# Last token's query from the raw column, its values as a column, own probabilities in fp32 with one eviction, scale in the exponentials, new instruction order

## Chip, cores and metric

The program runs on all 8 NeuronCores of one Trainium2 chip, each core taking one half (128 tokens) of one of the 4 sequences. No data passes between cores. The metric is the device time in microseconds of the slowest core.

## What is computed

Input is x (4 x 256 x 256) with a context of 64 values per token. Layer 0 is an adjacency attention (sigmoid of scores that are among the top 76 of 256), a norm, and a mixture of 16 experts with the 4 best of each token. Layer 1, which the change touches, is a causal attention over keys and values made of the context, followed by a recurrent FFN. Cut to what matters:

```python
# x2: output of layer 0, with its residual
qh = (layernorm(x2) @ Wq.T) as 16 heads of 16
k, v = split(context @ Wkv_expand.T)
attn = softmax(where(causal, qh @ kh.T / 4, min))
x3 = x2 + (attn @ vh) @ Wout.T
xf = layernorm(x3)
thought = (layernorm(xf) * in_gamma + in_beta)[last token] @ agg_w + agg_b
for _ in range(4):
    t = layernorm(thought) * pn_gamma + pn_beta
    thought = thought + gelu(t @ d1_w + d1_b) @ d2_w + d2_b
out = x3 + layernorm(xf + sigmoid(xf @ gate_w + gate_b) * (thought @ bc_w + bc_b)) * out_gamma + out_beta
```

So each core needs the last token of its sequence (one column) as well as its own 128. The column goes through a long chain of small steps, the own tokens through fewer and larger ones, and they meet at the broadcast.

## The kernel before

All is written in blocks, one for each engine, with semaphores between them; an engine runs its instructions in the order of the text. Features lie on partitions, in KT = 2 tiles of 128; a token is a column, column 0 being the last token (TC = 129). Products that must be precise at low cost are split: each fp32 operand becomes a high and a low fp16 part, and three products (`three()`) are summed. Weights are scaled by WS = 64. The first 75 us hold layer 0: context products, top-k on VectorE, norm, router, and the loop over 16 experts (`gate_up`, `down`), with evictions on VectorE and ScalarE and the split of the later weights (`chunk`) between them. The SP queue loads everything, in order.

Behind the experts the order of each engine is a list written by hand in `orders()`: names such as `turn.3` call the function of that name with that number. The stages there are:

- `norm_mean`, `norm_squares`, `norm_variance` and `norm_spread` normalize x2 for all 129 columns; `keep_warm` issues spare 512-column matmuls between them. A block of 60 small matmuls (L531) sums the weights times norm gammas, evicted by `norm_constants`.
- The last token: `last_norm`, `last_query` (product with wq, L690, and a query spread over 16 heads by a mask), `last_scores` (16 x 256, L661), `last_max`, `last_exps`, `last_turn` (transposes, with a copy), `last_values` (16 x 257 in fp32, L673), `last_column`, `last_project`, `last_x3`. `land` writes a column, its square and its product with gamma, each in two fp16 parts (L1184 to L1191). `normed` then forms low weights (L700), sums of the column and of its squares with fp16 ones (L720) and high weights (L707). `variance` turns the sums into a variance and POOL's `chain_power` (L982) raises it to -1/2; `centered` applies the mean. This is used in `aggregate` (which makes "thought") and in `first.0` to `first.3`. `gelu` and `second.k` close a round.
- The own tokens: `own_norm`, `own_q`, then 8 pairs of heads: `masks` and `scores` (512 columns a pair, in batches of three pairs and in six banks), `maxima` (a maximum, L1266, and a bias with log PS, L1267), `exps` (two of 256 columns, L870), `turn` (four fp32 transposes a pair, L589), whose eviction is done twice: ScalarE writes the fp16 high part (L879) and VectorE the low part (L1271). `values` (L602) multiplies: 2 heads x 6 terms of fp16, 17 columns each (16 values and a one for the sum). `attended` divides, `own_turn`, `own_x3`, `own_norm_out`, `own_norm_turn` and `gates` follow; `broadcast` multiplies the last column with bc_w.

The order on TensorE from the turns on is: turn.0 turn.1 turn.2 values.0 turn.3 first.0 values.1 turn.4 turn.5 values.2 turn.6 second.0 values.3 values.4 values.5 turn.7 first.1 values.6 values.7 second.1 own_turn first.2 own_x3 second.2 first.3 own_norm_turn gates second.3 broadcast.

The values product, for one pair:

```python
for hd in (2 * j, 2 * j + 1):
    terms = three(2)
    for n, (kt, vp, pp) in enumerate(terms):
        mm = pe.matmul(bank[4][:, hd * VW:(hd + 1) * VW], pT[:, pp, hd, kt, :], vals[:, vp, kt, hd * VW:(hd + 1) * VW],
                       start=(n == 0), stop=(n == len(terms) - 1))
```

Of the kernel before, what the change touches and what calls it, by code (L numbers as in the profile page):

```python
# [14 lines left out]
F16 = mybir.dt.float16  # L15
# [6 lines left out]
P = 128  # L22
NB = 4
SEQ = 256
D = 256
# [22 lines left out]
PS = 1024.0  # L48
FIRST_CHUNK = 5
KEYS_AT = FIRST_SPLIT + NSPLIT + 1  # L50
# [4 lines left out]
PACK = {"identsel": TC, "othersel": TC, "mask": SEQ, "parity": 2, "hmask2": KT * NH, "headrows": D, "pick": NE, "rbias": NE,  # L55
# [16 lines left out]
def orders():  # L72
# [4 lines left out]
            "own_spread last_query masks.0 last_scores own_q last_turn last_values scores.0 masks.1 scores.1 last_column "  # L77
# [6 lines left out]
        "dve": (  # L84
            "last_norm norm_constants last_query own_norm last_max last_turn own_q last_values maxima.0 maxima.1 maxima.2 "
# [4 lines left out]
        "pool": (  # L90
            "power.1 power.2 power.3 power.4 own_power.0 x3_beta power.5 "),
# [8 lines left out]
def chip_program(nc, a):  # L100
    with ExitStack() as ctx:
# [55 lines left out]
        val, vals = sb("val", [P, 2, D + 1]), sb("vals", [P, 2, 2, NH * VW], F16)  # L157
# [1249 lines left out]
```

## Time and profile before

| | |
|---|---|
| time, median of 3 runs | 126.31 us (126.16 to 127.69) |
| the profiled execution's own time | 126.65 us |
| span of its slowest core, first to last instruction | 124.6 us (121.8 to 124.6 over the cores) |
| mean granted TensorE clock, slowest core | 0.871 of full (0.865 to 0.901 over the cores) |
| TensorE busy | 109.3 us, 88% |
| VectorE busy | 86.9 us, 70% |
| ScalarE busy | 62.9 us, 50% |
| POOL busy | 31.0 us, 25% |

PE is TensorE (its matmuls) and PEld its weight loads, DVE is VectorE, ACT ScalarE, POOL GpSimd. Times are microseconds from the first instruction. A matmul on fp32 operands is issued as two records, a transpose as one. The clock is 1.00 at 2.4 GHz and 0.50 at 1.2 GHz. Neighbouring instructions of one line are merged into one row with their count. A matmul's end is modelled, so what a group costs in a full queue is read from start to start.

### The profile page before, as it was taken

Reading aid. Unit: us, or ns where it says so; the run is one execution under the profiler, and the core shown is the slowest. Engines: PE = TensorE matmul, PEld = TensorE weight load, DVE = VectorE, ACT = ScalarE, POOL = GpSimd, SP = SyncE. Lnnn points to the kernel's source line nnn. Section 1 sums busy time; section 2 is a strip of 40 time slices with the busy share of each in tenths; the row PEclk is TensorE's granted clock in tenths of the full one; section 3 lists DMA queues with packets and bytes.
Section 4 is the critical chain, followed back from the end, with each engine's and each line's share of the span. In section 5 each row is a group of like instructions: output and inputs, shape, how many; then the busy total and the mean of one; then the engine's idle time right before and its main releaser. Section 6 shows DMA issues by size and latency. Waiting matters only on the chain.

```text
span 124.6 us, 2989 instructions; the slowest of 8 cores (121.8 to 124.6 us)
## 1 busy us (share of the span) xinstructions
PE 109.3 (88%) x1143; PEld 86.7 (70%) x1143; DVE 86.9 (70%) x311; ACT 62.9 (50%) x146; POOL 31.0 (25%) x49
## 2 busy tenths in 40 slices
PE   6899999879999998999999999979667997878920
PEld 1367835646999998999999997643266996755600
DVE  0159999273846459999977754666998787679361
ACT  4107699451987676485685582021979532101200
POOL 3102889951000149900000000200001101019011
PEclk9999999999999999999999999999985555555555
DMA  2799999999999999836540000000000000000001
GB/s 67 117 216 318 317 317 344 315 361 363 266 362 358 333 320 353 263 85 177 144 133 31 0 0 0 5 0 0 0 5 0 3 5 0 5 0 5 0 0 42
DMA packets 5071, 17.55 MB, mean 141 GB/s; under 512 B 705, under 2 KB 1025, under 8 KB 5058
## 3 DMA queue, kind: packets, MB, share of 16 engines
q1 hardware_dynamic: 5058, 17.37, 44.5%
q8 instruction: 9, 0.15, 0.6%
q14 instruction: 4, 0.03, 0.1%
HBM read 17.24 MB, written 0.13 MB: 139 GB/s over the span
## 4 chain that ended last, share of the span: by engine, by line
PE 63%; DVE 18%; issue 10%; POOL 4%; ACT 2%; POOLq 1%; DVEq 0%
PE bank L456 15%; PE bank L474 10%; PE bank L338 8%; DVE mx L1266 4%; PE bank L589 4%; PE bank L453 3%; PE bank L700 2%; PE bank L602 2%; PE bank L369 2%; PE bank L382 2%; PE bank L385 1%; PE bank L344 1%; PE bank L707 1%; DVE nb L1267 1%; DVE h L1098 1%
## 5 line engine op out<-in xcount | busy, mean ns | idle before, releaser
L456 PE MATMUL bank<-xn,slots 128*128 128x129 f32 x208 | 25.6, 276 | 0.0
L456 PEld LDWEIGHTS bank<-xn,slots 128*128 128x128 f32 x208 | 24.2, 191 | 0.0
L797 ACT ACTIVATE g<-bank,gb 128x129 f32<-128x129 f32 x32 | 10.0, 364 | 11.5 <-PE bank L456 10.8
L338 PE MATMUL bank<-ones 128*128 128x512 f16 x41 | 13.9, 483 | 1.9 <-POOL mhalf L908 1.2
L474 PE MATMUL bank<-h,slots 128*128 128x129 f32 x104 | 13.6, 278 | 0.4 <-DVE h L1098 0.4
L474 PEld LDWEIGHTS bank<-h,slots 128*128 128x128 f32 x104 | 12.4, 191 | 0.9 <-DVE h L1098 0.9
L1103 DVE SCALAR_TENSOR_TENSOR chain<-stage,chain 128x512 f16<-128x512 f32 x13 | 9.7, 762 | 3.8 <-ACT chain L834 3.8
L1082 DVE TENSOR_SCALAR u<-bank,ub 128x129 f32<-128x129 f32 x32 | 9.6, 344 | 2.6 <-PE bank L456 2.5
L982 POOL TENSOR_TENSOR crstd<-cvar,mhalf 128x1 f32<-128x1 f32 x5 | 2.7, 548 | 28.4 <-DVE cvar L1203 28.4
L338 PEld LDWEIGHTS bank<-ones 128*128 128x128 f16 x41 | 4.7, 121 | 7.3 <-issue 3.3
L925 POOL TENSOR_TENSOR slots<-slots 128x1536 f16<-128x1536 f32 x3 | 9.3, 3106 | 0.0
L870 ACT ACTIVATE slots<-bank,nb 128x256 f32<-128x256 f32 x16 | 6.5, 472 | 4.0 <-DVE nb L1267 4.0
L1090 DVE SCALAR_TENSOR_TENSOR u<-u,scB 128x258 f32<-128x258 f32 x16 | 8.0, 507 | 0.8 <-ACT scB L827 0.8
L806 ACT ACTIVATE t<-g,limit 128x258 f32<-128x258 f32 x16 | 8.2, 511 | 0.4
L959 POOL TENSOR_TENSOR rstd<-vare,mhalf 128x2 f32<-128x2 f32 x2 | 1.4, 708 | 26.8 <-DVE vare L1039 26.8
L834 ACT ACTIVATE chain<-stage 128x512 f16<-128x512 f32 x13 | 7.7, 613 | 0.0
L589 PE MATMUL bank<-pack,slots 128*128 128x128 f32 x32 | 7.5, 401 | 0.0
L1098 DVE TENSOR_TENSOR h<-t,u 128x258 f32<-128x258 f32 x16 | 7.4, 464 | 0.0
L1013 DVE MAX8 top<-scB 128x8 f32<-128x256 f32 x18 | 6.7, 412 | 0.0
L879 ACT ACTIVATE slots<-bank 128x512 f16<-128x512 f32 x8 | 4.7, 596 | 3.9 <-PE bank L589 3.9
L1017 DVE MATCH_REPLACE8 scB<-top,scB 128x256 f32<-128x256 f32 x16 | 6.4, 408 | 0.0
L966 POOL TENSOR_TENSOR hh<-h,hh 128x258 f16<-128x258 f32 x3 | 2.0, 651 | 16.1 <-ACT hh L810 16.1
(255 smaller groups left out, 212.5 us busy)
## 6 DMA issues: line engine op xcount, KB each, us to landing
slots<-in_experts SPq DMA_DIRECT2D x16, 768.0 KB, 18.9
stage<-in_chain SPq DMA_DIRECT2D x13, 256.0 KB, 3.5
pack<-in_pack SPq DMA_DIRECT2D x1, 604.0 KB, 9.0
late<-in_late SPq DMA_DIRECT2D x1, 256.0 KB
xT<-in_xT SPq DMA_DIRECT2D x1, 129.0 KB, 2.3
wkv<-in_wkv SPq DMA_DIRECT2D x1, 128.0 KB, 3.3
out_x<-slots SPq DMA_DIRECT2D x1, 128.0 KB, 1.7
ctx<-in_ctx SPq DMA_DIRECT2D x1, 96.2 KB, 2.4
```

Source lines behind the costliest of these rows:

```text
L338: pe.matmul(b[:, :], ones16[:, :], ones16[:, :].unsqueeze(1).broadcast_to([P, 4, P]), start=True, stop=True)
L456: mm = pe.matmul(o, w32(e, which, kt, m), xn[:, kt, :], start=(kt == 0), stop=(kt == KT - 1))
L474: mm = pe.matmul(o, w32(e, 2, kt, m), h[:, e % RING, kt, :], start=False, stop=(last and m == kt == KT - 1))
L589: mm = pe.transpose(turn_bank(j)[:, c:c + P], pr[:, hd, kt * P:(kt + 1) * P], ident)
L797: act.activation(g[:, e % RING, m, :], bank[e % 2][:, m * TC:(m + 1) * TC], ACT.Relu, scale=-1 / WS if split(e) else -1.0, bias=gb[:, e, m ...
L806: act.activation(t[:, e % RING], g[:, e % RING], ACT.Gelu_apprx_sigmoid, scale=-1.0, bias=limit[:, :]).then_inc(swish_done, 1)
L834: act.activation(chain16[:, 0, c], stage_chunks[:, i % NSTAGE, :], ACT.Copy, scale=WS).then_inc(chain_hi, 1)
L925: pool.tensor_tensor(w[:, WE:2 * WE], split_stage(i), w[:, 0:WE], ALU.subtract).then_inc(w_lo, 1)
L1082: dve.tensor_scalar(u[:, e % RING, m, :], bank[2 + e % 2][:, m * TC:(m + 1) * TC], ub1[:, e, m:m + 1], scale * (1 + GLIM), ALU.add, ALU.mi ...
L1090: dve.scalar_tensor_tensor(u[:, e % RING], u[:, e % RING], scale * (1 - GLIM), over(scB[:, e, :]), ALU.max, ALU.mult).then_inc(u_scored, 1)
L1098: dve.tensor_tensor(h[:, e % RING], t[:, e % RING], u[:, e % RING], ALU.mult).then_inc(h_done, 1)
L1103: dve.scalar_tensor_tensor(chain16[:, 1, c], stage_chunks[:, i % NSTAGE, :], WS, chain16[:, 0, c], ALU.mult, ALU.subtract).then_inc(chain_ ...
```

## The change

It rewrites what follows the experts, and little ahead of them. The parts:

- **Last token's query.** x2's column is written first (th, with a split in two fp16 parts) and goes through `normed("wq", ...)` as it is; sums of wq (8 matmuls with fp16 ones, ahead of it, evicted to `qsum`) take off the mean, and 1/std is multiplied in with the head mask. x2 is formed for the own 128 tokens after it. The full norm of x2 goes, and so do three groups of spare matmuls behind the experts.
- **Last token's values.** Scores are also formed with keys on partitions (`last_keys`), the maximum is subtracted by a matmul with a diagonal (`last_shift`), exponentials come out as columns in two parts, and values are summed as columns (`last_values`, 16 small matmuls). `last_column` has five linked VectorE steps and no matmul.
- **fp32 sums.** In `normed` sum and sum of squares come from one pair of fp32 matmuls with the column as weights, ahead of the low weights; `land` and `variance` lose instructions.
- **Own probabilities.** One fp32 eviction on ScalarE, no low part on VectorE; `values` are 2 heads x 2 fp32 matmuls. Values are held in fp32, and once more in fp16 for the last token.
- **Scale in the exponentials.** The own q is made of centred, not normalized tokens; 1/std comes from token statistics (`own_stats`, POOL's `own_power.0`, `own_scale`) and is the scale operand of the exponentials; the bias -max x scale is made by POOL (`shift`) instead of VectorE.
- **Order and banks.** New lists for all engines; five score banks and batches of 3, 2 and 3 pairs; the 60 weight sums move behind `last_values`.
- The constants lose `headrows` (128 KB).

The diff, cut:

```diff
-            "own_spread last_query masks.0 last_scores own_q last_turn last_values scores.0 masks.1 scores.1 last_column "
-            "last_project masks.2 scores.2 aggregate turn.0 turn.1 turn.2 values.0 turn.3 first.0 values.1 "
-            "turn.4 turn.5 values.2 turn.6 second.0 values.3 values.4 values.5 turn.7 first.1 values.6 values.7 second.1 "
-            "own_turn first.2 own_x3 second.2 first.3 own_norm_turn gates second.3 broadcast "),
+            "last_query own_mean own_turned masks.0 last_scores last_keys last_shift own_q last_values sums last_project scores.0 "
+            "masks.1 aggregate scores.1 masks.2 scores.2 turn.0 turn.1 first.0 values.0 turn.2 turn.3 values.1 turn.4 values.2 "
+            "turn.5 turn.6 values.3 values.4 second.0 turn.7 first.1 values.5 values.6 values.7 second.1 own_turn first.2 own_x3 "
+            "second.2 first.3 own_norm_turn gates second.3 broadcast "),
         "act": (
-            "last_exps own_q exps.0 exps.1 exps.2 exps.3 exps.4 exps.5 exps.6 turn.0 exps.7 turn.1 gelu_table turn.2 turn.3 "
-            "turn.4 turn.5 gelu.0 turn.6 turn.7 gelu.1 own_turn gelu.2 own_norm_turn gelu.3 gates "),
+            "own_turned own_hi last_exps own_q exps.0 exps.1 exps.2 exps.3 exps.4 turn.0 exps.5 exps.6 turn.1 turn.2 exps.7 turn.3 "
+            "turn.4 gelu_table gelu.0 turn.5 turn.6 turn.7 gelu.1 own_turn gelu.2 own_norm_turn gelu.3 gates "),
         "dve": (
-            "last_norm norm_constants last_query own_norm last_max last_turn own_q last_values maxima.0 maxima.1 maxima.2 "
-            "last_column maxima.3 maxima.4 maxima.5 last_x3 maxima.6 maxima.7 x3_variance aggregate turn.0 thought turn.1 "
-            "variance.0 first.0 turn.2 activations.0 turn.3 gelu_low.0 turn.4 turn.5 second.0 turn.6 variance.1 turn.7 "
-            "first.1 activations.1 attended gelu_low.1 second.1 own_turn variance.2 first.2 activations.2 gelu_low.2 own_x3 "
-            "second.2 own_norm_out variance.3 first.3 own_norm_turn activations.3 gelu_low.3 second.3 "),
+            "last_variance last_centered last_query own_center own_stats last_max own_lo last_low last_column own_q norm_constants "
+            "last_x3 maxima.0 maxima.1 x3_variance aggregate maxima.2 maxima.3 maxima.4 maxima.5 thought maxima.6 variance.0 "
+            "maxima.7 first.0 activations.0 gelu_low.0 second.0 variance.1 first.1 activations.1 gelu_low.1 attended second.1 "
+            "variance.2 own_turn first.2 activations.2 gelu_low.2 own_x3 second.2 own_norm_out variance.3 first.3 own_norm_turn "
+            "activations.3 gelu_low.3 second.3 "),
         "pool": (
-            "power.1 power.2 power.3 power.4 own_power.0 x3_beta power.5 "),
+            "power.1 own_power.0 own_scale shift.0 shift.1 shift.2 shift.3 shift.4 power.2 shift.5 shift.6 power.3 shift.7 power.4 "
+            "power.5 own_power.1 power.6 x3_beta "),
...
-        BATCH = 3
-        batches = [range(i, min(NP, i + BATCH)) for i in range(0, NP, BATCH)]
+        batches = [range(0, 3), range(3, 5), range(5, NP)]
 
         def scores_bank(j):
-            return bank[(0, 1, 2, 3, 5, 4, 0, 1)[j]]
+            return bank[j % 5]
 
         def turn_bank(j):
-            return bank[(2, 3, 5, 0)[j % 4]]
+            return bank[(3, 5, 0, 1)[j % 4]]
...
-            keep_warm(2)
-            norm_mean(2, x2, TC)
...
+                for n, (kt, wp) in enumerate((kt, wp) for wp in range(2) for kt in range(KT)):
+                    mm = pe.matmul(bank[5][:, 300 + m:301 + m], chain("wq", wp, kt, m), ones16[:, 0:1], start=(n == 0), stop=(n == 2 * KT - 1))
+            mm.then_inc(qsum_mm, 1)
...
-                        pe.wait_ge(xn_hi, 1)
-                    elif j == 5:
-
                         pe.wait_ge(q_ready, 1)
-                    elif j >= 6:
-
-                        pe.wait_ge(p_exp, 2 * (j - 6) + 2)
+                    elif j >= 5:
+
+                        pe.wait_ge(p_exp, 2 * (j - 5) + 2)
...
-                    terms = three(2)
-                    for n, (kt, vp, pp) in enumerate(terms):
-                        mm = pe.matmul(bank[4][:, hd * VW:(hd + 1) * VW], pT[:, pp, hd, kt, :], vals[:, vp, kt, hd * VW:(hd + 1) * VW],
-                                       start=(n == 0), stop=(n == len(terms) - 1))
+                    for kt in range(2):
+                        mm = pe.matmul(bank[4][:, hd * VW:(hd + 1) * VW], pT[:, hd, kt, :], vals[:, kt, hd * VW:(hd + 1) * VW],
+                                       start=(kt == 0), stop=(kt == 1))
...
+                    for n, (ft, kp, qp) in enumerate(three()):
+                        pe.matmul(bank[7][:, kt * NH:(kt + 1) * NH], k16[:, kp, ft, kt * P:(kt + 1) * P], qlast16[:, qp, ft, :],
+                                  start=(kt == n == 0), stop=False)
...
+                pe.matmul(bank[7][:, 0:2 * NH], one[0:NH, :].broadcast_to([NH, P]), diag[:, :].unsqueeze(1).broadcast_to([NH, 2, NH]), start=False, stop=True).then_inc(last_mm, 1)
...
+                for vp, pp in ((0, 0), (1, 0), (0, 1)):
+                    if pp:
+                        pe.wait_ge(last_lo, 1)
+                    for kt in range(2):
+                        p = pl16[:, pp, kt * NH:(kt + 1) * NH]
+                        for ft in range(KT):
+                            pe.matmul(bank[7][:, 64 + ft * NH:64 + (ft + 1) * NH], v16[:, vp, kt, ft * P:(ft + 1) * P], p, start=first, stop=False)
+                            first = False
+                        if vp == 0:
+                            mm = pe.matmul(bank[7][:, 64 + KT * NH:64 + (KT + 1) * NH], ones16[:, :], p, start=False, stop=(pp == kt == 1))
...
+                pe.wait_ge(c_th, n - (n > 1))
+                for kt in range(KT):
+                    mm = pe.matmul(bank[6][:, 300:302], cols[:, kt, 0:1].broadcast_to([P, P]), cols[:, kt, 0:2], start=(kt == 0), stop=(kt == KT - 1))
+                mm.then_inc(c_mean, 1)
+                pe.wait_ge(c_hi, n)
                 low_weights(name, 320, KT, ms, width, times_gamma)
-                pe.wait_ge(c_lo, 2 + n)
-                for i in range(2 * KT):
-                    mm = pe.matmul(bank[6][:, 300:302], ones16[:, :], parts[:, i // KT, i % KT, 0:2], start=(i == 0), stop=(i == 2 * KT - 1))
-                mm.then_inc(c_mean, 1)
+                pe.wait_ge(c_lo, n)
...
-                act.wait_ge(s_max, j + 1)
+                act.wait_ge(s_shift, j + 1)
                 for hd in (2 * j, 2 * j + 1):
-                    act.activation(pr[:, hd, :], scores_bank(j)[:, hd % 2 * SEQ:(hd % 2 + 1) * SEQ], ACT.Exp, scale=HD ** -0.5 / WS,
+                    act.activation(pr[:, hd, :], scores_bank(j)[:, hd % 2 * SEQ:(hd % 2 + 1) * SEQ], ACT.Exp, scale=pscale[:, 0:1],
...
-                act.activation(pT[:, 0, 2 * j:2 * j + 2], turn_bank(j)[:, :].rearrange("p (h k c) -> p h k c", h=2, k=2),
-                               ACT.Copy).then_inc(phi_ready, 1)
+                act.activation(pT[:, 2 * j:2 * j + 2], turn_bank(j)[:, :].rearrange("p (h k c) -> p h k c", h=2, k=2),
+                               ACT.Copy).then_inc(pt_ready, 1)
...
+            def shift(j):
+
+                two = slice(2 * j, 2 * j + 2)
+                pool.wait_ge(s_max, j + 1)
+                if j == 0:
+                    pool.wait_ge(pscale_ready, 1)
+                pool.tensor_scalar(nb[:, two], mx[:, two], pscale[:, 1:2], None, ALU.mult).then_inc(s_shift, 1)
...
+            dve.wait_ge(qsum_mm, 1)
+            dve.tensor_scalar(qsum[:, :], bank[5][:, 300:300 + KT], -D ** 0.5, None, ALU.mult)
...
+            sums_last = pairs(bank[4][:, 0:KT * TC])[:, :, 0]
+            dve.scalar_tensor_tensor(th, sums_last, 1 / WS, x1[:, :, 0], ALU.mult, ALU.add).then_inc(c_th, 1)
+            dve.scalar_tensor_tensor(parts[:, 0, :, 1], sums_last, 1 / WS, x1[:, :, 0], ALU.mult, ALU.add).then_inc(c_hi, 1)
+            columns_done[0] += 1
+            dve.wait_ge(c_hi, columns_done[0])
+            dve.tensor_tensor(parts[:, 1, :, 1], th, parts[:, 0, :, 1], ALU.subtract).then_inc(c_lo, 1)
+            dve.scalar_tensor_tensor(x2[:, :, 1:TC], pairs(bank[4][:, 0:KT * TC])[:, :, 1:TC], 1 / WS, x1[:, :, 1:TC], ALU.mult, ALU.add).then_inc(ln_x, 1)
+            dve.sem_inc(x2_ready, 1)
...
-                dve.scalar_tensor_tensor(th, src, scale, add, ALU.mult, ALU.add)
-                link("dve", dve, dve.scalar_tensor_tensor(parts[:, 0, :, 0], src, scale, add, ALU.mult, ALU.add))
-                dve.tensor_tensor(cols[:, :, 2], th, const(gamma), ALU.mult)
-                dve.tensor_tensor(parts[:, 0, :, 2], th, const(gamma), ALU.mult).then_inc(c_hi, 1)
-                columns_done[0] += 1
-                dve.tensor_tensor(cols[:, :, 1], th, th, ALU.mult)
-                link("dve", dve, dve.tensor_tensor(parts[:, 0, :, 1], th, th, ALU.mult))
-                dve.tensor_tensor(parts[:, 1], cols[:, :, :], parts[:, 0], ALU.subtract).then_inc(c_lo, 1)
...
+                dve.scalar_tensor_tensor(th, src, scale, add, ALU.mult, ALU.add).then_inc(c_th, 1)
+                columns_landed[0] += 1
+                dve.wait_ge(c_th, columns_landed[0])
+                dve.tensor_tensor(parts[:, 0, :, 1], th, const(gamma), ALU.mult).then_inc(c_hi, 1)
+                columns_done[0] += 1
+                link("dve", dve, dve.tensor_tensor(cols[:, :, 2], th, const(gamma), ALU.mult))
+                dve.tensor_tensor(parts[:, 1, :, 1], cols[:, :, 2], parts[:, 0, :, 1], ALU.subtract).then_inc(c_lo, 1)
...
-                link("dve", dve, dve.tensor_copy(cmean[:, :], bank[6][:, 300:302]))
-                link("dve", dve, dve.scalar_tensor_tensor(nvar[:, :], cmean[:, 0:1], cmean[:, 0:1], cmean[:, 1:2], ALU.mult, ALU.subtract))
-                dve.tensor_scalar(cvar[:, :], nvar[:, :], -factor * WS ** 2, eps * WS ** 2, ALU.mult, ALU.add).then_inc(c_var, 1)
...
+                link("dve", dve, dve.tensor_scalar(nvar[:, :], bank[6][:, 301:302], bank[6][:, 301:302], bank[6][:, 300:301], ALU.mult, ALU.subtract))
+                dve.tensor_scalar(cvar[:, :], nvar[:, :], -factor * WS ** 2 / D, eps * WS ** 2, ALU.mult, ALU.add).then_inc(c_var, 1)
...
+                dve.wait_ge(last_mm, 3)
+                link("dve", dve, dve.reciprocal(rl[:, :], bank[7][:, 64 + KT * NH:64 + (KT + 1) * NH]))
+                link("dve", dve, dve.scalar_tensor_tensor(wm[:, :, :], pairs(const("hmask2")), 1 / WS / D, over(rl[:, :]), ALU.mult, ALU.mult))
+                link("dve", dve, dve.tensor_tensor(ol[:, :, :], pairs(bank[7][:, 64:64 + KT * NH]), wm[:, :, :], ALU.mult))
+                link("dve", dve, dve.tensor_reduce(lastcol[:, :], ol[:, :, :], AXX, ALU.add))
+                split_column(lastcol[:, :])
...
-                link("dve", dve, dve.tensor_reduce(mx[:, two], pairs(scores_bank(j)[:, :], 2), AXX, ALU.max))
-                dve.tensor_scalar(nb[:, two], mx[:, two], -HD ** -0.5 / WS, math.log(PS), ALU.mult, ALU.add).then_inc(s_max, 1)
-
-            def lows_turned(j):
-                dve.wait_ge(phi_ready, j + 1)
-                dve.tensor_tensor(pT[:, 1, 2 * j:2 * j + 2], turn_bank(j)[:, :].rearrange("p (h k c) -> p h k c", h=2, k=2),
-                                  pT[:, 0, 2 * j:2 * j + 2], ALU.subtract).then_inc(plo_ready, 1)
```

## Rows read from the trace of the kernel before

**Rows 1.** Busy time and granted clock by stretches, core 0.
```profile
core 0: us, PE busy (x) PEld busy (x) DVE busy (x) ACT busy (x) POOL busy (x), PEclk, DMA share, GB/s
88.00:92.00 4.00, 2.20 (x33) 1.08 (x34) 3.76 (x18) 3.57 (x9) 0.00 (x0) 1.00 0.00 0
...
93.00:100.00 7.00, 6.28 (x93) 5.76 (x92) 5.39 (x25) 5.67 (x12) 1.10 (x2) 0.50 0.00 1
```

**Rows 2.** Instructions in order: start, us, engine, line; the last token's query.
```profile
75.48 0.43 DVE L1138 SCALAR_TENSOR_TENSOR x<-bank,x 128x258 f32<-128x258 f32 x1 [1.95 <-PE bank L474]
...
77.61 1.54 PE L531 MATMUL bank<-norm,chain 128*128 128x2 f16 x56
...
80.01 0.45 PE L690 MATMUL bank<-part,chain 128*128 128x1 f16 x12
...
80.89 0.19 DVE L1161 TENSOR_TENSOR qlast<-qlast 128x32 f16<-128x32 f32 x1
```

**Rows 3.** The same view, from the first own scores to thought.
```profile
84.92 0.82 PE L573 MATMUL bank<-slots,q 32*128 32x512 f16 x9
...
86.58 0.69 DVE L1266 TENSOR_REDUCE mx<-bank 128x2 f32<-128x512 f32 x1
86.70 2.43 ACT L870 ACTIVATE slots<-bank,nb 128x256 f32<-128x256 f32 x6 [3.13 <-DVE nb L1267]
...
90.82 0.15 DVE L1184 SCALAR_TENSOR_TENSOR cols<-bank,cen 128x2 f32<-128x2 f32 x1
...
91.93 2.23 PE L589 MATMUL bank<-pack,slots 128*128 128x128 f32 x12
...
94.73 0.21 DVE L1184 SCALAR_TENSOR_TENSOR cols<-y,crstd,bsum 128x2 f32<-128x2 f32 x1
```

**Rows 4.** The same view, last values and the round behind them.
```profile
105.25 0.49 PE L602 MATMUL bank<-vals,slots 128*128 128x17 f16 x12 [0.61 <-DVE slots L1271]
...
107.46 0.16 DVE L1184 SCALAR_TENSOR_TENSOR cols<-y,thb 128x2 f32<-128x2 f32 x1
...
109.43 0.54 POOL L982 TENSOR_TENSOR crstd<-cvar,mhalf 128x1 f32<-128x1 f32 x1 [4.29 <-DVE cvar L1203]
...
110.07 0.23 DVE L1230 SCALAR_TENSOR_TENSOR a<-y,crstd,bsum 128x8 f32<-128x8 f32 x1 [0.30 <-POOL crstd L982]
...
114.93 1.46 PE L648 MATMUL bank<-chain,slots 128*128 128x256 f16 x6
```

**Rows 5.** The same view, prices of small products, transposes and spare matmuls.
```profile
13.69 0.99 PE L392 MATMUL bank<-sq,onesD 128*128 128x1 f32 x4
14.55 0.99 PE L395 MATMUL bank<-onesD,xT 128*128 128x1 f32 x4
15.40 5.28 PE L338 MATMUL bank<-ones 128*128 128x512 f16 x12
...
20.89 1.89 PE L338 MATMUL bank<-ones 128*128 128x512 f16 x8
...
29.50 1.06 PE L433 MATMUL bank<-pack,xn 128*128 128x16 f32 x8 [0.15 <-DVE xn L1051]
30.41 2.03 PE L456 MATMUL bank<-xn,slots 128*128 128x129 f32 x16
...
97.43 1.95 PE L589 MATMUL bank<-pack,slots 128*128 128x128 f32 x8
...
99.17 0.52 PE L602 MATMUL bank<-vals,slots 128*128 128x17 f16 x12
...
101.32 1.11 PE L602 MATMUL bank<-vals,slots 128*128 128x17 f16 x36
```

**Rows 6.** Core 3, instructions in order, then busy time and clock by stretches.
```profile
94.69 0.64 PE L589 MATMUL bank<-pack,slots 128*128 128x128 f32 x4
95.17 0.54 PE L700 MATMUL bank<-parts,chain 128*128 128x1 f16 x16
...
94.00:95.00 1.00, 0.88 (x17) 0.63 (x16) 0.96 (x7) 0.98 (x3) 0.00 (x0) 0.83 0.00 0
...
101.00:102.00 1.00, 1.00 (x40) 0.96 (x37) 0.90 (x6) 0.45 (x1) 0.00 (x0) 0.58 0.00 0
```

More of the change, by code:

```diff
@@ L512, in _ @@
                     down(e - LAG)
[L515 to L516 removed]
+            pe.wait_ge(chain_lo, 1)
             for m in range(KT):
[L519 to L533 removed]
@@ L534, in _, with sums @@
-            mm.then_inc(norm_mm, 1)
-            keep_warm(2)
+                for n, (kt, wp) in enumerate((kt, wp) for wp in range(2) for kt in range(KT)):
+                    mm = pe.matmul(bank[5][:, 300 + m:301 + m], chain("wq", wp, kt, m), ones16[:, 0:1], start=(n == 0), stop=(n == 2 * KT - 1))
+            mm.then_inc(qsum_mm, 1)
+            def sums():
+                pe.wait_ge(chain_lo, NCHUNK)
+                pe.wait_ge(norm16_ready, 1)
+                pe.wait_ge(cen_ready, 1)
+                at = 400
+                for name, ms, width, v in (("d1", HT, HID, 2), ("agg", KT, D, 0)):
+                    for m in range(ms):
+                        terms = three()
+                        for n, (kt, wp, xp) in enumerate(terms):
+                            mm = pe.matmul(bank[5][:, at:at + 2], chain(name, wp, kt, m, width), norm16[:, xp, v:v + 2, kt],
+                                           start=(n == 0), stop=(n == len(terms) - 1))
+                        at += 2
+                mm.then_inc(norm_mm, 1)
@@ new lines, in own_mean, with own_turned @@
+            def own_mean():
+                pe.wait_ge(x2_ready, 1)
+                pe.wait_ge(ln_x, 2)
+                for kt in range(KT):
+                    mm = pe.matmul(bank[5][:, 0:P], onesD[:, :], x2[:, kt, 1:TC], start=(kt == 0), stop=(kt == KT - 1))
+                mm.then_inc(own_mean_mm, 1)
+            def own_turned():
+                for m in range(KT):
+                    mm = pe.transpose(bank[3][:, m * P:(m + 1) * P], x2[:, m, 1:TC], ident)
+                mm.then_inc(x2t_mm, 1)
@@ L689, in product @@
                         pe.wait_ge(c_lo, n_col)
-                    mm = pe.matmul(bank[7][:, 310 + m:311 + m], chain(name, wp, kt, m), src(xp, kt), start=(n == 0), stop=(n == len(terms) - 1))
+                    mm = pe.matmul(bank[6][:, 310 + m:311 + m], chain(name, wp, kt, m), src(xp, kt), start=(n == 0), stop=(n == len(terms) - 1))
                 mm.then_inc(c_mm, 1)
@@ L728, in second @@
                 high_weights("d2", 360, HT, KT, D, lambda xp, kt: apart[:, xp, kt])
[L730 to L735 removed]
+            run = {"last_query": lambda: normed("wq", 1, KT, D), "last_scores": last_scores, "last_keys": last_keys, "last_shift": last_shift,
+                   "last_values": last_values, "last_project": lambda: product("wout", column, 2), "aggregate": lambda: normed("agg", 3, KT, D),
+                   "first": lambda k: normed("d1", k + 4, HT, HID), "second": second, "sums": sums, "broadcast": broadcast,
+                   "own_mean": own_mean, "own_turned": own_turned, "own_q": own_q, "masks": masks, "scores": scores, "turn": turn, "values": values,
+                   "own_turn": own_turn, "own_x3": lambda: own_project("wout", bank[1], o16, o_hi, o_lo).then_inc(x3_mm, 1),
+                   "own_norm_turn": own_norm_turn, "gates": gates}
             for name, args in run_order["pe"]:
@@ L977, in _ @@
             pool.tensor_tensor(rows16[:, 1], rows64[:, :], rows16[:, 0], ALU.subtract).then_inc(rows_ready, 1)
-            power(2, 2)
             def chain_power(n):
```

264 lines of the change are left out of this document (124 added, 140 removed).

## The prediction

> **What bounds the kernel now.** I read busy time by stretches, then the instructions in order of time. The program has two halves. To 75.5 us TensorE streams the experts. The change leaves that half alone but for 128 KB less of constants, which no wait there depends on, so I cost it at nothing. All that is rewritten comes after VectorE forms x2 at 75.48 [rows 2]. From there two chains share the engines. The column of the last token goes query, probabilities, output, x3, "thought", then four FFN rounds (first, GELU, second) and a broadcast. The own 128 tokens go q, scores, exponentials, turns, values, projection, gate. The column lands as x3 at 90.82, as thought at 94.73, after round two at 107.46; the own path's scores begin at 84.92, its turns at 91.93, and its last values at 105.25 [rows 2, 3, 4].
>
> Which engine ends the waits? In 88 to 92 VectorE is busy 3.76 of 4 us and TensorE 2.20: the maxima bound it. In 93 to 100 TensorE is busy 6.28 of 7 us, so between the turns and the last values its fixed order is the bound [rows 1]. Its granted clock there is 0.50, the 1.2 GHz level. That stretch has eight turns, eight groups of values, two "first" and one "second"; each change of its work counts in full.
>
> **The column, up to x3.** Before, a full normalization of x2 (means, squares, power) precedes the query; the split query's last part starts at 80.89 and takes 0.19 [rows 2]. After, the raw column goes through wq at once, while its sums are formed, and 1/std is multiplied in later. Worked forward: eight one-column matmuls for the sums of wq, on whose result VectorE now waits first, cost 8 x 0.04 (12 take 0.45, [rows 2]) and about 0.15 of hand-over, so the column starts at 75.95; 0.2 for itself; four fp32 records for the sums 0.5; two VectorE steps 0.5; the power 0.54 [rows 4] and hand-overs; three masked-query instructions 0.5. The query is ready at 78.4, 2.7 earlier than 81.08. Scores, maximum, exponentials and values keep about their length: a transposed score product (12 small matmuls, 0.45) and a shift matmul replace the transpose, its copy and a 257-column fp32 product. I take the values at 82.0. Then VectorE has five linked small steps, 1.25 us, where it had two; the 60 small matmuls of the norm sums (56 in 1.54, [rows 2]) now lie here, to 83.6, and hide them. The projection ends at 84.1 and x3 lands at 84.3, not 90.82. The rest of those 6.5 us is queueing: before, the column waited on VectorE behind maxima of 0.69 each [rows 3].
>
> **The own path up to the turns.** It centres only; the mean matmul now follows the query. Its q low part is placed behind the column's last step on VectorE, so it is ready at 83.9 and the scores start at 84.1, 0.8 earlier. Maxima lose their second instruction, but the shift goes to POOL: I take 0.3, under its power's 0.54 [rows 4], so the first exponentials start at 86.0 in place of 86.70 [rows 3]. Five score banks instead of six make the masks of pairs 5 to 7 wait for exponentials 0 to 2, of 0.81 a pair (six in 2.43, [rows 3]); the last mask can go at 88.9. The turns start at 90.0, 1.9 earlier. POOL takes the x3 power only after shift.4, which waits for maximum 4 at about 88.9; behind it wait "thought" and all later rounds. Thought lands at 90.4, 4.3 earlier; 2.4 of the column's lead are given back there.
>
> **Turns and values, the term that decides.** Per pair of heads VectorE loses a low part, and ScalarE keeps one eviction, now fp32. VectorE does not bound this stretch, so this buys only waits of TensorE, which I put at 0.5 us in all. TensorE keeps four transposes and changes 12 fp16 matmuls of 17 columns for 4 fp32 ones. An fp32 matmul is two records. Before, 36 fp16 ones take 1.11 us, 31 ns each, so a pair costs 0.37, at the 1.2 GHz level even [rows 5]. The nearest fp32 row (128x128 weights, 16 columns) has 8 records from 29.50 to 30.41: 0.91. That was at 2.4 GHz. For 1.2 GHz I take the four one-column records from 13.69 to 14.55, 0.215 each: the clock column reads full there, but 12 of the 512-column matmuls that follow take 0.44 us each, 8 later ones 0.24, so it was the lower level [rows 5]. Eight such records are 1.72. So weights, not columns, set the price: a pair's values go from 0.37 to 0.91 or 1.72. Bounds: below, the old 0.37 if only columns counted; above, 1.72 plus the 17 columns twice, 1.9. I take 0.91 and 1.72. A turn costs 0.48 at the high level (94.69 to 95.17 on core 3, [rows 6]) and 0.87 at the low one (8 transposes from 97.43 to 99.17, [rows 5]). The fp32 sums in each round take 0.46 or 0.86 in place of 0.11.
>
> On weights in fp32 the Trainium skill, TensorE: Matmul & The Clock Gate, section Weight-path perf modes — Fast Weight Load (FWL) and DoubleRow, says that the quick weight load is not given to fp32 operands, which speaks against this edit as the rows do. [...]
>
> The queue at the high level, from 90.0: 8 turns 3.8, 8 values 7.3, two firsts at 1.36 (0.46 for the sums, 0.9 for 32 small matmuls at 28 ns, as those of [rows 2]) 2.7, one second 0.9: 14.7, and 0.5 of waits: the last values end at 105.2. Before, they end at 105.25 + 0.37 = 105.6 [rows 4]. So even at the full clock the lead is spent. Every values group at the low level adds 0.81, every turn 0.40, the sums of first.1 0.4.
>
> **The clock.** It fell at about 92.8 on core 0 and did not return, although TensorE was busy all the time. On core 3 it was full from about 94.3 to 101.2, 7 us, over this same mixture of turns, small matmuls and values, and then fell with TensorE busy 1.00 of 1 us [rows 6]. The stretch 84 to 90 is now denser than before, since the maxima no longer pace it, so I expect no fall ahead of the turns and the same 7 us from 90.0: to 97. By the order, turns 0 to 4, first.0 and values 0 to 2 are done by then (6.5 and the waits). Left are 5 values, 3 turns and a first: 4.05 + 1.2 + 0.4 = 5.65. The last values end at 110.85, 5.25 later.
>
> **Behind them.** From landing to GELU input was 107.46 to 110.07, 2.6 us [rows 4]. After: 0.2 to the column, 0.86 sums, low weights 0.5, high weights 0.6, two VectorE steps 0.45, hand-over: 2.7. Two VectorE copies and the squares go, but the sums now stand ahead of the products on TensorE. I take 0.15 a round, 0.3 in all. The gate, broadcast and last norm are unchanged.
>
> Sum: 124.6 + 5.25 + 0.3 = 130.15 of span. The profiled execution took 126.65, 2.05 around its span, and lies 0.34 above the median of 126.31. So 132.2 for such an execution, **131.9 us** in terms of the median.
>
> **Rivals.** (1) The clock falls as early as before, at 92.8: then three more values and three more turns are slow, 3.65 more, 135.6; from ahead of the scores, 137. For it: the slowest of eight cores counts, and core 0 lost it there. Against: the gaps of 88 to 92 go. (2) The clock holds until the last values: span 124.6 - 0.4 + 0.3, 126.2, no change; to the end, with gate and broadcast products at half their 1.46 [rows 4], 124.7. For it core 3's 7 us, against it that it fell there with a busy engine. (3) The other sign: small fp32 products cost what fp16 ones do, 8 records of 31 ns, 0.25. Its place is each values group; the queue then ends 8 x 0.66 earlier at the high level, near 100, GELU waits bind it instead, and the time is about 121.5. It decides below 0.55 us a group; both fp32 rows speak against it. (4) The order misfires instead: ScalarE takes GELU 0 only after four more exponential pairs, five turns and a table load, and POOL's shifts gate those, so TensorE idles 2 us ahead of second.0 with the clock high: 126.2 + 2, 128.2.
>
> **Numbers.** Forecast with its neighbours (fall at 95 to 99, 130 to 134) 0.42; (1) 0.24; (2) 0.16; (3) 0.10; (4) 0.08. The measurement tells about 2% from no change, 123.8 to 128.8. Faster by more has (3) and a little of (2): 0.12. Within has most of (2) and half of (4): 0.20. Slower 0.68. The range leaves out the far ends of (1) and most of (3): 124.5 to 136.5.
>
> **What would show it.** The x3 landing near 84.3 and thought near 90.4; a values group of 8 records in 0.9 or 1.7 us; last values near 111 and TensorE busy over 95% from 90 on; clock 1.00 to about 97. It would be wrong if a group took 0.4 us, if the clock stayed full, or if thought landed after 94.

## The result and the profile after

The changed kernel takes 135.83 us (median of 4 runs, 135.24 to 136.01), the kernel before beside it 126.77: ratio 1.071, 95% interval 1.059 to 1.084. I forecast 131.9 and slower. The direction, the price of the products and most steps of the column came out as worked; the size did not, by 3.9 us (a rise of 9.1 us over the kernel beside it, where I had forecast 5.6). In some executions, whatever the kernel, the cores of one die show a lower granted clock and the time is some per cent longer; the ratios below leave these out on both sides, and where none are left there is no ratio.

The profiled execution took 136.0 us, 1.9 around a span of 134.1 us. Its busy time by stretches, core 0:

```profile
core 0: us, PE busy (x) PEld busy (x) DVE busy (x) ACT busy (x) POOL busy (x), PEclk, DMA share, GB/s
76.00:80.00 4.00, 3.23 (x36) 2.17 (x36) 2.99 (x14) 1.09 (x4) 1.57 (x4) 1.00 0.02 4
80.00:82.00 2.00, 2.00 (x76) 2.00 (x74) 1.15 (x6) 0.38 (x1) 0.00 (x0) 0.89 0.02 4
82.00:84.00 2.00, 2.00 (x36) 0.92 (x33) 1.24 (x9) 0.00 (x0) 0.00 (x0) 0.50 0.00 0
...
92.00:96.00 4.00, 4.00 (x49) 4.00 (x48) 2.39 (x9) 2.79 (x6) 1.14 (x3) 0.50 0.00 0
96.00:100.00 4.00, 4.00 (x21) 4.00 (x21) 0.00 (x0) 1.99 (x4) 0.00 (x0) 0.50 0.00 0
...
112.00:116.00 4.00, 4.00 (x48) 3.94 (x49) 0.69 (x3) 0.00 (x0) 0.00 (x0) 0.50 0.00 0
```

On this core the clock stands at 0.50, the 1.2 GHz level, from 82 us on; before, it was full through 92 and at 0.50 from 93 on [rows 1]. On the other seven cores of the changed kernel it fell between 82.4 and 84.6, and on cores 3, 4 and 6 it came back for about 3.4 us, beginning at 91 to 93. TensorE is busy without a gap from 92 to 116 us; VectorE has nothing to do in 96 to 100. The instructions in order of time, core 0:

```profile
74.84 0.15 DVE L1183 SCALAR_TENSOR_TENSOR cols<-bank,x 128x2 f32<-128x2 f32 x1
...
80.90 0.26 DVE L1236 RECIPROCAL rl<-bank 128x16 f32<-128x16 f32 x1 [0.68 <-PE bank L705]
...
82.65 1.47 PE L586 MATMUL bank<-slots,q 32*128 32x512 f16 x9
82.83 0.16 DVE L1244 SCALAR_TENSOR_TENSOR cols<-bank,cenc 128x2 f32<-128x2 f32 x1
...
85.28 1.93 ACT L900 ACTIVATE slots<-bank,nb,pscale 128x256 f32<-128x256 f32 x4 [4.39 <-POOL nb L1034]
...
88.75 0.29 POOL L1034 TENSOR_SCALAR nb<-mx,pscale 128x2 f32<-128x2 f32 x1 [0.31 <-DVE mx L1325]
89.00 0.56 POOL L1009 TENSOR_TENSOR crstd<-cvar,mhalf 128x1 f32<-128x1 f32 x1
...
90.73 1.97 PE L605 MATMUL bank<-pack,slots 128*128 128x128 f32 x8
...
91.44 0.21 DVE L1244 SCALAR_TENSOR_TENSOR cols<-y,crstd,bsum 128x2 f32<-128x2 f32 x1
...
94.06 1.87 PE L616 MATMUL bank<-vals,slots 128*128 128x17 f32 x8
...
95.76 1.95 PE L605 MATMUL bank<-pack,slots 128*128 128x128 f32 x8
...
109.84 5.28 PE L616 MATMUL bank<-vals,slots 128*128 128x17 f32 x24
...
114.96 0.56 PE L725 MATMUL bank<-apart,chain 128*128 128x1 f16 x16
...
116.19 0.16 DVE L1244 SCALAR_TENSOR_TENSOR cols<-y,thb 128x2 f32<-128x2 f32 x1
```

Read from start to start: eight fp32 records of a pair's values take 1.70 us (94.06 to 95.76), the last three pairs 5.12. Before, 36 fp16 matmuls of three pairs took 1.11 [rows 5]. x3 lands at 82.83 (90.82 before), thought at 91.44 (94.73), and the second round at 116.19 (107.46) [rows 3, 4]. The column's lead is there, and the queue of TensorE spends it and 8.7 us more.

### The profile page after: what moved, and what is told of

Same layout as the page of the kernel before. It is cut to its first block, busy times and chain, and to the rows that moved or that the text cites. A ratio compares the mean times of both kernels' runs of the same rounds, so it can differ in the third digit from the quotient of the medians.

```text
span 134.1 us, 2930 instructions; the slowest of 8 cores (130.6 to 134.1 us)
## 1 busy us (share of the span) xinstructions
PE 122.9 (92%) x1127; PEld 100.8 (75%) x1127; DVE 79.0 (59%) x278; ACT 63.9 (48%) x147; POOL 34.0 (25%) x59
## 4 chain that ended last, share of the span: by engine, by line
PE 76%; DVE 9%; issue 8%; POOL 3%; ACT 2%; POOLq 1%; DVEq 0%
PE bank L459 14%; PE bank L616 10%; PE bank L477 9%; PE bank L341 7%; PE bank L605 5%; PE bank L456 3%; PE bank L743 3%; PE bank L586 2%; PE bank L732 2%; PE bank L725 2%; PE bank L372 2%; PE bank L385 1%; PE bank L388 1%; PE bank L577 1%; PE bank L534 1%
## 5 line engine op out<-in xcount | busy, mean ns | idle before, releaser
L1009 POOL TENSOR_TENSOR crstd<-cvar,mhalf 128x1 f32<-128x1 f32 x6 | 3.3, 556 | 48.5 <-DVE cvar L1202 48.5
L616 PEld LDWEIGHTS bank<-vals,slots 128*128 128x128 f32 x64 | 14.2, 332 | 0.0
L616 PE MATMUL bank<-vals,slots 128*128 128x17 f32 x64 | 14.0, 368 | 0.0
L341 PE MATMUL bank<-ones 128*128 128x512 f16 x35 | 11.9, 495 | 1.4 <-POOL mhalf L939 1.2
L900 ACT ACTIVATE slots<-bank,nb,pscale 128x256 f32<-128x256 f32 x16 | 7.7, 566 | 4.9 <-POOL nb L1034 4.9
L909 ACT ACTIVATE slots<-bank 128x512 f32<-128x512 f32 x8 | 4.8, 600 | 9.6 <-PE bank L605 9.4
L341 PEld LDWEIGHTS bank<-ones 128*128 128x128 f16 x35 | 4.1, 124 | 6.7 <-issue 3.3
L605 PE MATMUL bank<-pack,slots 128*128 128x128 f32 x32 | 8.1, 427 | 0.0
L605 PEld LDWEIGHTS bank<-pack,slots 128*128 128x128 f32 x32 | 6.7, 239 | 0.8 <-ACT slots L900 0.8
L1325 DVE TENSOR_REDUCE mx<-bank 128x2 f32<-128x512 f32 x8 | 5.3, 687 | 3.0 <-PE bank L586 2.9
```

Of the source, the lines that this page charges most:

```text
L341: pe.matmul(b[:, :], ones16[:, :], ones16[:, :].unsqueeze(1).broadcast_to([P, 4, P]), start=True, stop=True)
L605: mm = pe.transpose(turn_bank(j)[:, c:c + P], pr[:, hd, kt * P:(kt + 1) * P], ident)
L616: mm = pe.matmul(bank[4][:, hd * VW:(hd + 1) * VW], pT[:, hd, kt, :], vals[:, kt, hd * VW:(hd + 1) * VW], start=(kt == 0), stop=(kt == 1))
```

## The experiments

**One part undone, one part alone.** The first kernel is the changed one with own probabilities and own values in two fp16 parts again:

```diff
-                    for kt in range(2):
-                        mm = pe.matmul(bank[4][...], pT[:, hd, kt, :], vals[:, kt, ...])
+                    for n, (kt, vp, pp) in enumerate(three(2)):
+                        mm = pe.matmul(bank[4][...], pT[:, pp, hd, kt, :], vals[:, vp, kt, ...])
```

> The changed kernel with one part undone: own probabilities and values again in two fp16 parts, 12 small matmuls a pair and a low part on VectorE. Theory (price of fp32 weights): a values group falls from 1.72 to 0.4 us at the 1.2 GHz level, 8 x 1.3 = 10.5 us less in TensorE's queue, 1 to 2 of it given back as waits for the low parts; span 125 to 126, so ratio to before about 1.00 to 1.01. Rival (the lost clock or the new order carries the slowdown, not the price): groups get cheap but TensorE waits instead, span stays above 130.

Measured: 127.14 us, ratio 1.009 (1.007 to 1.012), as the theory had it. The second is the kernel before with this part alone:

> The kernel before with only one part of the change: own probabilities in fp32 with one eviction, values as 2 x 2 fp32 matmuls a pair. Theory (price): eight groups from 0.37 to 1.72 us with the clock low from 93 us, 10.8 more in TensorE's queue, 1 to 2 of waits saved: ratio 1.07 to 1.08. Rival (the freed evictions of VectorE pay for it, and the rest of the change costs): ratio 1.00 to 1.02.

Measured: 135.38 us, ratio 1.073 (1.070 to 1.077), the changed kernel's loss. So the products' type makes the whole slowdown: put alone into the kernel before it loses as much, and with it undone the rest of the change leaves 1.009, and 1.001 in a kernel further below. I call the first kernel the split kernel. Three pairs of values at the low level, core 0, first in the split kernel, then in the kernel before with fp32 values:

```profile
104.79 1.11 PE L619 MATMUL bank<-vals,slots 128*128 128x17 f16 x36
```

```profile
103.45 5.28 PE L600 MATMUL bank<-vals,slots 128*128 128x17 f32 x24
```

**The clock.** Before, six spare matmuls of 512 columns and wider products stood between the column's steps. In the changed kernel the last of 512 columns there are three mask products at 76.5, and from 80.3 to 82.65 TensorE runs products of one to 16 columns alone. This kernel is the changed one with nine spare ones put in:

```diff
-            "last_query own_mean own_turned masks.0 last_scores last_keys last_shift own_q last_values sums last_project scores.0 "
+            "last_query own_mean own_turned masks.0 warm.2 last_scores last_keys warm.2 last_shift own_q warm.2 last_values sums warm.3 last_project scores.0 "
```

> The changed kernel with nine spare 512-column matmuls (2, 2, 2 and 3) put between the last token's small products, nothing else. Theory (the removed spare matmuls let the clock fall at 83 us): the clock stays full until after the turns begin, scores and some values groups run at the high level, 0.81 us a group and 0.4 a turn saved, less up to 1 us for the spare ones: span 129 to 131. Rival (the clock falls there anyway): same fall near 83 and 1 to 2 us more, span 135 to 136.

Measured: 136.49 us, ratio 1.085 (1.080 to 1.090), the rival's figure. On cores 0, 3 and 4 the clock fell at 83 to 84 us, on cores 1, 2, 5 and 7 at 89 to 90, about where the turns begin, and all seven have spans of 131.7 to 135.5. On core 6 it stayed full to 100.5, and that core is the experiment:

```profile
core 0: 134.1 us, clock 0.785
core 1: 131.7 us, clock 0.852
...
core 5: 135.5 us, clock 0.794
core 6: 125.6 us, clock 0.900
```

Instructions in order of time on that core 6:

```profile
92.05 1.04 PE L616 MATMUL bank<-vals,slots 128*128 128x17 f32 x8
92.94 1.07 PE L605 MATMUL bank<-pack,slots 128*128 128x128 f32 x8
93.85 0.98 PE L616 MATMUL bank<-vals,slots 128*128 128x17 f32 x8
94.68 0.63 PE L605 MATMUL bank<-pack,slots 128*128 128x128 f32 x4
...
101.30 5.28 PE L616 MATMUL bank<-vals,slots 128*128 128x17 f32 x24
```

A group takes 0.83 to 0.89 us from start to start here, half of 1.70, and the span is 125.6, 8.5 below the 134.1 of the changed kernel's core 0, though still above the 121.8 to 124.6 of the kernel before. Even here the last three groups fell into the low level (its clock is 0.57 in 100 to 104). It is not one odd case: two more of the kernel's four executions have a core of 125.6 at a mean clock of 0.90, and in one execution of the changed kernel itself, without the spare ones, core 1 had 125.9 at 0.875. So the loss is a product of two things: fp32 products, and a clock that halves under them.

In the split kernel, eleven spare matmuls of 512 columns between the last token's products and eight of 256 inside the score stage held the clock on all cores to 95 us at least (the edit, cut to the second part):

```diff
-            "masks.1 aggregate scores.1 masks.2 scores.2 turn.0 ...
+            "spare.2 masks.1 aggregate spare.2 scores.1 spare.4 masks.2 scores.2 turn.0 ...
```

> e1_split with more spare matmuls: 11 of 512 columns between the last token's products and 8 of 256 columns inside the score stage. Theory: all cores keep the clock past the scores, 8 masks and 8 score groups at the high level save about 3 us against e1_split, less 1 for the spare ones: 123 to 125, ratio 0.975 to 0.99. Rival (spare ones cost what they bring): ratio 1.00 to 1.02.

Measured: 126.94 us, ratio 1.004 (1.000 to 1.008). Core 0 of the split kernel without them, then with them:

```profile
84.00:92.00 8.00, 7.53 (x42) 2.56 (x37) 4.62 (x14) 4.78 (x10) 1.90 (x6) 0.50 0.01 2
```

```profile
84.00:92.00 8.00, 7.20 (x97) 3.88 (x95) 5.25 (x19) 4.30 (x10) 1.90 (x6) 1.00 0.01 2
```

TensorE busy 7.53 of 8 us went with the low level, 7.20 with the full one. And the full clock gave the split kernel little; my 0.975 to 0.99 was a miss. On core 0 x3 landed 1.8 us later, at 85.82 for 84.00 (0.3 of it a later start of the column), since the spare matmuls stand ahead of it, and the faster scores only made this good: thought came at 92.49 for 92.55. The values themselves cost nearly the same at both levels, 12 matmuls 0.30 in place of 0.37 [rows 5]; this kernel's core 0, where the clock was full:

```profile
94.03 0.45 PE L619 MATMUL bank<-vals,slots 128*128 128x17 f16 x12
94.33 0.64 PE L606 MATMUL bank<-pack,slots 128*128 128x128 f32 x4
```

The same spare matmuls in the changed kernel, with its fp32 products, gave 144.06 us in a first series and no ratio; this is the second:

> The kernel after (fp32 products) with eleven spare matmuls of 512 columns between the last token's products and eight of 256 inside the scores stage; the same kernel as in the study's seventh run, which gave no verdict. Theory (the price of the products and the clock's level multiply): on cores whose clock stays full until the last scores a values group takes 0.85 us and the span is 126 to 129; the slowest core is between 130 and 135 if the clock then falls among the turns. Rival (the clock has no part in the loss and the products alone make it): spans of 132 to 134 whatever the granted clock.

Measured: 143.9 us, no ratio. In the profiled execution, cores with a mean clock of 0.89 to 0.90 had spans of 126.1 to 127.3, those with 0.83 to 0.87 130.1 to 131.6; that goes with core 6 above, and doesn't show it anew. Two further kernels settle nothing. The split kernel with the nine spare matmuls, for which I had forecast 0.99 to 1.01, took 134.36 us, ratio 1.062 (1.053 to 1.070), but four of its cores had a granted clock of 0.81 from 40 us on, ahead of the edit; the other four had spans of 124.6 to 126.2. The changed kernel with 26 more spare ones among turns and values took 148.53, with no ratio.

**The order behind thought.** In the split kernel with these spare matmuls the lead of the column was 2.2 us at thought (92.49 on core 0, against 94.73 [rows 3]) and 0.3 at the second round's landing (107.16 against 107.46 [rows 4]). GELU's input stood ready at 96.09 and was taken at 100.57, on ScalarE behind one exponential pair, four evictions and a table load. The edit moves the GELU up, and the round's products and VectorE steps likewise (ScalarE's list, cut):

```diff
-            "... turn.1 turn.2 exps.7 turn.3 turn.4 gelu_table gelu.0 turn.5 turn.6 turn.7 gelu.1 ..."
+            "... turn.1 turn.2 exps.7 gelu_table gelu.0 turn.3 turn.4 turn.5 turn.6 gelu.1 turn.7 ..."
```

> The two-part products with all the spare matmuls of the scores stage, but with a new order: ScalarE loads the GELU table and takes the first GELU right behind the last exponentials, ahead of the evictions of turns 3 and 4, and the round's products are moved up likewise. In the kernel without this edit, core 0 had the first GELU's input ready at 96.09 us and took the GELU at 100.57, because two exponential pairs, five evictions and a table load of 1.28 us stood ahead of it. Theory (the lead of the last token's column is lost in ScalarE's fixed order): the GELU comes at about 99.2, the landings behind it come 1 to 1.4 us earlier, and the time is 125.4 to 126.3, a ratio of about 0.99 to the kernel before. Rival (from there on the lead is spent again: the values and evictions pushed behind the GELU come late, and the own path's projection ends the waits): the same time, ratio 1.00 to 1.01.

Measured: 138.1 us, no ratio. The six cores with the full clock in 60 to 76 us had spans of 125.9 to 127.3, where the same kernel without this edit had 123.2 to 125.2. That settles no time, but speaks for the rival, and the rows of core 0 show its mechanism. The GELU came at 99.18, 1.4 earlier as worked, and the second round landed at 106.41 for 107.16. But the last pair's values waited for VectorE's low part, and `own_turn` behind them started at 109.00 for 106.83:

```profile
107.69 0.49 PE L619 MATMUL bank<-vals,slots 128*128 128x17 f16 x12 [0.87 <-DVE slots L1349]
109.00 0.69 PE L627 MATMUL bank<-pack,slots 128*128 128x128 f32 x2 [0.81 <-DVE slots L1357]
```

**The microsecond of the first half.** The column starts at 74.84, where x2 came at 75.48 before. I had costed the first half at nothing. First suspect: 128 KB less of constants.

```diff
-PACK = {..., "hmask2": KT * NH, "pick": NE, ...
+PACK = {..., "hmask2": KT * NH, "headrows": D, "pick": NE, ...
```

> The changed kernel with the 128 KB of constants that it dropped loaded again, unread. Theory (the 1.0 us that the changed kernel is ahead at the end of the experts comes from transfers landing earlier, so that POOL's split of the third expert ends before VectorE's square of the means): POOL starts that split 0.4 to 0.7 us later, the square takes 0.8 again in place of 0.3, and the end of the experts moves 0.7 to 1.0 later; span about 135. Rival (the head start comes from elsewhere): no change.

Measured: 135.95 us, ratio 1.078 (1.075 to 1.082), and POOL's third cast at 22.55 as without the bytes. The transfers' size is out. Their landing is not: on the cores of the kernel before, x2 follows the start of ScalarE's second cast (a wait for in_experts) one for one, 14.86 and 75.01 on core 3, 15.35 and 75.48 on core 0, 15.64 and 75.79 on core 6, 60.15, 60.13 and 60.15 apart. How late it lands varies with the execution and the core: in the kernel before with fp32 values the same transfers let that cast start at 14.34 on core 0 and at 15.26 on core 5. In the execution that I worked from, the delay is about 0.6 us of core 0, since cores 5 and 1, which didn't wait, have x2 at 74.77 and 74.81.

What POOL's work costs in this half came out by comparing the kernels in 48 to 54 us, core 3. In the order before, changed, split, and before with fp32 values:

```profile
48.00:54.00 6.00, 5.64 (x51) 5.45 (x50) 6.00 (x13) 3.49 (x9) 4.52 (x4) 1.00 0.79 265
```

```profile
48.00:54.00 6.00, 5.61 (x51) 5.42 (x50) 6.00 (x13) 3.45 (x10) 4.31 (x4) 1.00 0.69 232
```

```profile
48.00:54.00 6.00, 4.99 (x43) 4.61 (x42) 6.00 (x9) 3.45 (x10) 5.67 (x5) 1.00 0.56 178
```

```profile
48.00:54.00 6.00, 6.00 (x55) 5.86 (x54) 6.00 (x17) 3.84 (x9) 3.68 (x3) 1.00 0.67 214
```

TensorE is busy 5.6, 5.6, 5.0 and 6.0 of 6 us, VectorE 6.0 in all of them but with 13, 13, 9 and 17 instructions, as POOL has 4.5, 4.3, 5.7 and 3.7 us of work. My split kernel had added a third subtraction on POOL. VectorE's own durations in it (core 3), beside POOL and then away from it:

```profile
48.39 0.86 DVE L1145 TENSOR_TENSOR h<-t,u 128x258 f32<-128x258 f32 x1
48.93 1.30 POOL L1006 TENSOR_TENSOR vals<-val,vals 128x512 f16<-128x512 f32 x1
49.17 1.34 DVE L1137 SCALAR_TENSOR_TENSOR u<-u,scB 128x258 f32<-128x258 f32 x1
...
62.19 0.42 DVE L1145 TENSOR_TENSOR h<-t,u 128x258 f32<-128x258 f32 x1
62.53 0.42 DVE L1137 SCALAR_TENSOR_TENSOR u<-u,scB 128x258 f32<-128x258 f32 x1
```

0.42 becomes 0.86 and 1.34 while POOL works, and TensorE waits for h. VectorE's instruction that reads a PSUM bank instead (L1129) keeps its 0.30 us, beside POOL at 47.87 as away from it at 61.67. The Trainium skill, SBUF — State Buffer, section SBUF: two separate sides, says that a VectorE operation with two inputs in SBUF and a GpSimd operation that reads SBUF lock each other out for the whole instruction. The traces agree: the stretched instructions are those with both inputs in SBUF. To test it, the third subtraction goes and ScalarE copies the low part (0.6 us, behind the last gates):

```diff
-                    pool.tensor_tensor(vcols[:, 1, ...], val64[...], vcols[:, 0, ...], ALU.subtract).then_inc(v2_ready, 1)
+                act.activation(vcols[:, 1, ...], v16[:, 1]..., ACT.Copy).then_inc(v2_ready, 1)
```

> The kernel after with own probabilities and own values in two fp16 parts, as in the study's first run, but the low part of the own values is copied by ScalarE (0.6 us, behind the last gates) from the low part that exists for the last token, instead of being formed by a third subtraction on POOL at 48.8 us. Theory (POOL's subtractions between 45 and 53 us slow VectorE, whose h TensorE waits for, so that the first half is as long as POOL has work there; it was 76.1 us to the last token's column in the first run, 74.8 in the kernel after, and x2 came at 74.1 where a subtraction was taken from the kernel before): TensorE busy 5.6 of 6 us in 48 to 54 in place of 5.0, the column at 74.8 to 75.0, and the time 125.9 to 126.2, a ratio of 1.000. Rival (the 1.2 us came from elsewhere, or is spent again behind the column): the column at 76.1 or the time at 127.1, a ratio of 1.009.

Measured beside the next one: 126.66 us, ratio 1.001 (0.998 to 1.004); TensorE 5.60 in 48 to 54, and the column at 74.83 to 74.85 on five of eight cores, where it was at 76.05 to 76.16 on seven of the split kernel. So a POOL subtraction there costs the column 1.2 us.

**A version as fast as the kernel before, or slightly faster.** The same with the spare matmuls of the score stage, and POOL's last subtraction and rows held back behind the twelfth expert:

```diff
+            pool.wait_ge(h_done, 12)
             pool.wait_ge(vhi_ready, 1)
             pool.tensor_tensor(v16[:, 1], val64[:, :, :], v16[:, 0], ALU.subtract).then_inc(vlo_ready, 1)
```

> The same two-part kernel with the copy, with the eleven spare matmuls of 512 columns and eight of 256 columns that held the clock through the scores stage, and with the last subtraction and the three row operations of POOL held back until VectorE has finished twelve experts' h. Theory: TensorE is busy over 5.9 of 6 us in 48 to 54, some of the stall moves to 60 to 66 but costs less since VectorE is idle there for a part of the time; the last token's column starts at 74.0 to 74.5, and the time is 124.9 to 125.5, a ratio of 0.990 to 0.996. Rival (the column waits behind the own path's exponentials anyway): 126.0, a ratio of 1.00.

Measured: 125.97 us, ratio 0.993 (0.989 to 0.996), spans 122.6 to 123.6. The interval lies below 1, but 0.7% is less than the 2% from which I would call a kernel faster. By the ratios (0.993 over 1.071) it is 7% below the changed one. POOL's work held back did not do what I expected. Core 3:

```profile
48.00:54.00 6.00, 6.00 (x54) 5.85 (x53) 5.69 (x17) 3.88 (x10) 0.00 (x0) 1.00 0.91 276
...
66.00:72.00 6.00, 5.75 (x52) 5.56 (x51) 4.50 (x12) 3.95 (x10) 5.12 (x4) 1.00 0.00 0
```

The stall left 48 to 54 (TensorE 6.00 for 5.60) and came back in the main in 66 to 72, where POOL's work now lies (5.12 us; TensorE 5.75 for 6.00). The column starts at 74.84 on most cores, as in the kernel before this one; I had said 74.0 to 74.5. The gain lies in the slowest cores, not in all: the second round lands at 105.61 and 105.77 on core 3 of the kernel without and with these edits, but at 107.08 and 105.12 on core 0, and the spans draw together from 123.0 to 125.7 into 122.6 to 123.6, with a mean clock of 0.866 to 0.909 in place of 0.817 to 0.868. I take it for the clock's, held by the spare matmuls. Alone, in the split kernel, these took the ratio from 1.009 to 1.004, with intervals that overlap; no run has the held-back POOL work alone.

## Why the prediction was right or wrong

**The first half, costed at nothing: wrong by a term of 1.1 us, a gain.** The column starts 1.1 earlier than the 75.95 forecast: about 0.6 is the late transfer of the execution that I worked from. Some 0.4 more on cores that didn't wait (x2 at 74.8 before; 74.84 less my 0.47, 74.4, after) I can't place; POOL has as many subtractions there in both kernels.

**The column up to x3: right, 1 to 1.5 early.** Query at 77.57 (78.4 forecast), values near 80.9 (82.0), x3 at 82.83 (84.3): the first half's 1.1 and 0.4 more.

**The own path: right until the clock.** The scores start at 82.65, but at the low level, 1.47 for nine matmuls in place of 0.82 [rows 3]. That ate the lead: first exponentials at 85.28 (86.0), turns at 90.73 (90.0), thought at 91.44 (90.4), with POOL's power right behind shift.4, at 88.75 and 89.00, as worked.

**The price of the products: right at both levels.** 0.91 and 1.72 forecast; 0.83 to 0.89 and 1.57 to 1.71 measured. On its level the Trainium skill, TensorE: Matmul & The Clock Gate, section LDWEIGHTS (loading the stationary operand), has 128 over 1.2, 107 ns, which is 0.86 for eight: the traces agree at 2.4 GHz, and at 1.2 GHz show 0.20 to 0.21 each. Rival (3), that small fp32 products are cheap, is refuted by every one of these rows.

**The clock: wrong, and this is the step that failed.** I wrote that I expected "no fall ahead of the turns and the same 7 us from 90.0". It fell at 82 us on core 0, ahead of the scores, and stayed low; on no core did it last beyond 84.6. My reading of core 0 before was loose as well: the fall lies between 92.5 and 92.75, and TensorE was busy 6.28 of the next 7 us [rows 1], not all the time. I had looked at how densely 84 to 90 would be filled and not at 76 to 84, where the change takes out the spare matmuls and the wide products (three times two, and the 257-column values) and leaves, from 80.3 to the scores, products of one to 16 columns. That wide spare products hold the clock is shown by the split kernel with and without them; that taking the old ones out is what made it fall is argued, since the change also moved everything around them. Not five values, three turns and one first were slow, but all eight, eight and two: 3 x 0.81 + 5 x 0.40 + 0.4, 4.8 more. The start adds 0.7. Against it, TensorE never waited from 90.73 on (I had put 0.5), a slow group took 1.65 and not 1.72 (all eight 1.70 + 1.57 + 1.57 + 3.27 + 5.12 = 13.23; 0.5 less), and the two firsts took 1.57 and not 1.76 (0.4), their four fp32 records for the sums 0.71 (92.49 to 93.20) and not 0.86. In all 4.8 + 0.7 - 0.5 - 0.5 - 0.4 = 4.1: the last values end at 115.0 in place of 110.85. This is rival (1) in its stronger form, "from ahead of the scores, 137", to which I gave too small a part of the chance; I argued against it from the gaps of 88 to 92 alone.

**Behind the values: right.** 19.1 us from the last values to the end (134.1 - 115.0), 19.3 forecast; landing to GELU input 2.61 (116.19 to 118.80), 2.7 forecast.

**Rival (2), the clock holds, 126.2 of span:** core 6 of the kernel with nine spare matmuls, whose clock held to 100.5, had 125.6. **Rival (4), the order misfires:** not in the changed kernel, where TensorE has no gap for the GELU to fall into; in the split kernel with the clock held its mechanism is there. The GELU comes 4.5 us behind its input, and TensorE is idle 1.2 us of 92 to 100, where I had put 2.

## What to carry to other kernels

A product of 128x128 fp32 weights with few columns costs mainly its weights and not its columns (at 1.2 GHz 0.21 us a record with 17 columns, 0.18 with the two of the sums), so three fp16 terms can be cheaper than one fp32 term: here 1.11 against 5.1 us for three pairs at that level. When a change makes the work ahead of a TensorE-bound stretch smaller, price that stretch at both clock levels, and ask what now keeps the clock up before it begins, not only inside it. And count a POOL subtraction beside VectorE instructions with two SBUF inputs as VectorE's time.

## What the runs showed of the hardware that I had not expected

fp16 matmuls of 17 columns cost 25 ns each at 2.4 GHz and 31 at 1.2, while fp32 records go from 0.10 to 0.21 us: changing the type of a small product also ties it to the clock. A POOL subtraction of 1.3 to 1.6 us stretched a 0.42 us VectorE instruction to 0.86 and the next to 1.34. And a cast that waited for an early transfer, and started 0.8 us apart between cores of one execution (14.86 to 15.64), moved x2, 60 us later, by as much (75.01 to 75.79).
